# Start-up order of a fused attention and soft-mixture kernel: projection weights second in the transfers, ahead of phi on GpSimd, and 15 dummy products instead of 28

## The chip, the cores and the metric

The kernel runs on all 8 cores of one Trainium2 chip, four cores on each of two dies. The cores do not talk to each other: each works on its own rows of the output and repeats the shared part of the work. The metric is the device time in microseconds of the slowest core. TensorE (PE) multiplies matrices, VectorE (DVE), ScalarE (ACT) and GpSimd (POOL) work element by element, and SyncE (SP) issues the transfers from memory.

## The reference, cut to what matters

```python
xn = layernorm(x)                        # x: 16 x 256 x 128 tokens
y = x + attention(xn) + mixture(xn)

# attention: differential, 16 heads of 64, causal
q, k, v = xn @ Wq, xn @ Wk, xn @ Wv      # each split in two halves of 16 heads
a1, a2 = softmax(mask(q1 k1^T / 8)), softmax(mask(q2 k2^T / 8))
o = (a1 v1 - lam * (a2 v2)) * 0.2        # lam from four small vectors (lq1, lk1, lq2, lk2)
attention = o @ Wo

# mixture: 64 experts of 32 slots
logits = xn @ phi_w^T + phi_b            # 4096 tokens x 2048
D = softmax(logits over slots); C = softmax(logits over experts)
X = clip(D^T xn); X = tanh(layernorm(X)) # 2048 x 128
mixture = C @ (X @ expert_w + expert_b)
```

## The kernel before, in words

Each core owns 512 tokens (4 tiles of 128, `OWN = 4`). For those it computes the attention and the combine side of the mixture; for all 32 token tiles it computes the logits and the dispatch side, since every slot sums over every token. The logits are cut in 4 quarters of 512 columns (`NQ = 4`, `quarter(j)`), so there are `STEPS = 128` pairs of a token tile and a quarter. One loop over the step `n` is written out on each engine in the same order. At step `n` PE makes `logits(n + 2)` early on, ACT and DVE and GpSimd do the softmax over slots of the steps behind it, and PE multiplies the normalised tile into `ps_x` (`dispatch`, L542) five steps later. The attention is cut in 8 units of 4 heads (`NU`), and its pieces are placed in the same loop by hand (`attend`). Each engine works through its list in order; semaphores tie the lists together.

Every large product is made from two-part operands: the value rounded to the fast 32-bit format (the "high" part, made by an ACT copy) and the rest (the "low" part, a subtraction on DVE or GpSimd). `product3` (L164, L165, L166) makes one product of them with three matrix instructions of 512 columns.

What happens before the loop, engine by engine, is what the change touches:

- SP issues the transfers in a fixed order: the own tokens `xn` (L298), the first quarter of phi in two tensors, `phi_raw` (L299) and `phi_last` (L300), then the projection weights of unit 0, `w_raw` (L301), then the small vectors `lq`, then the other quarters of phi (L304, L305), and the rest. Each of the first four is 256 KB.
- DVE and ACT compute the statistics of the own tokens and normalise them: two tiles by ACT (L810), two by DVE (L1203). ACT then makes the high part of the projection weights (`split_projections`, L792), waits for the transposed tokens, copies them twice (L816, L822), makes the high part of phi (L961, which waits for GpSimd's subtraction), loads the table of the exponential, and takes the projections (L859) and the logits (L830) out of PSUM.
- GpSimd sets constants, waits for the statistics, subtracts the last row from the first quarter of phi (`subtract_last_row(0)`, L364) and makes the low part of the projection weights (`split_projections(0)`, L339). The first thing in its loop is `subtract_last_row(1)`, again L364. From then on it does nothing until `phi_low(1)` (L399).
- DVE makes the low parts of the transposed tokens (L1049, L1051) and of the first quarter of phi (L1190).
- PE starts with dummy products on a constant (`warm_up`, L702), transposes the own tokens (L499), does 5 more dummy products, and then works in this order: projection 0, projection 1, logits of step 0, projection 2, logits of step 1, projection 3, logits of step 2. The transposition waits for the normalised tokens (`xn_done`), a projection for the low parts of tokens and weights (`xs_lo`, `a_lo`), the logits for the low part of phi (`phi_lo`).

Of the kernel before, what the change touches and what calls it, by code (L numbers as in the profile page):

```python
# [32 lines left out]
W_QK, W_V, W_O = 2 * G * DH, GV, D  # L33
# [110 lines left out]
def wait(eng, sem, value):  # L144

    if value > 0:
        eng.wait_ge(sem, value)


def f32(ap):  # L150
    return ap.bitcast(F32)
# [17 lines left out]
def build(nc, x, x_own_t, w, lqk, phi_tb, phi_end, expert_w, expert_b, out):  # L169
    with ExitStack() as ctx:  # L170
        def sb(name, shape, dt=F32):
            return ctx.enter_context(nc.sbuf_tensor(name, shape, dt))
# [4 lines left out]
        def sem(name):  # L177
            return ctx.enter_context(nc.semaphore(name))
# [36 lines left out]
        w_raw = sb("w_raw", [P, 2, W_QK + W_V + W_O])  # L215
# [17 lines left out]
        w_in = [sem("w_in0"), sem("w_in1")]  # L233
# [32 lines left out]
        def quarter(j):  # L266
            return slice(j * BK, (j + 1) * BK)

        def columns(g):
            return slice(g * PT, (g + 1) * PT)  # L270

        def raw(u):
            return w_raw[:, u % 2]
# [13 lines left out]
        @block.sync  # L287
        def _(sp):
            def load_weights(u):

                wait(sp, wo_lo, u - 1)
                wait(sp, v_lo, u - 1)
                sp.dma_start(raw(u), w[u]).then_inc(w_in[u % 2], 16)

            def load_experts(c):
                sp.dma_start(ew[c % 2][:], expert_w[c]).then_inc(ew_in[c % 2], 16)

            sp.dma_start(xn[:, 0:OWN, :], x[:, 0:OWN, :]).then_inc(x_in0, 16)  # L298
            sp.dma_start(phi_raw[:, quarter(0)], phi_tb[:, quarter(0)]).then_inc(phi_in[0], 16)  # L299
            sp.dma_start(phi_last[:, quarter(0)], phi_end[:, quarter(0)]).then_inc(phi_in[0], 16)  # L300
            sp.dma_start(w_raw[:, 0, 0:W_QK], w[0, :, 0:W_QK]).then_inc(w_in[0], 16)  # L301
            sp.dma_start(lq, lqk).then_inc(lqk_in, 16)
            for j in range(1, NQ):
                sp.dma_start(phi_raw[:, quarter(j)], phi_tb[:, quarter(j)]).then_inc(phi_in[j], 16)  # L304
                sp.dma_start(phi_last[:, quarter(j)], phi_end[:, quarter(j)]).then_inc(phi_in[j], 16)  # L305
                if j == 1:
                    sp.dma_start(w_raw[:, 0, W_QK:], w[0, :, W_QK:]).then_inc(w_rest_in, 16)
            sp.dma_start(xn[:, OWN:4 * OWN, :], x[:, OWN:4 * OWN, :]).then_inc(x_in1, 16)
            sp.dma_start(xn[:, 4 * OWN:, :], x[:, 4 * OWN:, :]).then_inc(x_in2, 16)

            sp.wait_ge(ones_set, 2)
            for part in xT:
                row = f32(part[D - 1:D, columns(0)]).unsqueeze(1).to_broadcast([1, NXG - 1, PT])
                sp.dma_start(f32(part[D - 1:D, PT:]).rearrange("p (g c) -> p g c", c=PT), row).then_inc(ones_in, 16)
            load_weights(1)
            per_tile = expert_b.rearrange("(t r) h -> r t h", r=QT)
            for r in range(QT):
                sp.dma_start(eb[NP_ * r:NP_ * (r + 1)], per_tile[r].partition_broadcast(NP_)).then_inc(eb_in, 16)

            sp.wait_ge(phi_lo, NQ)  # L320
            for c in range(2):
                load_experts(c)
            for u in range(2, NU):
                load_weights(u)
            sp.wait_ge(xq_mm, 1)
            sp.dma_start(xres, x_own_t).then_inc(xres_in, 16)
            for c in range(2, NQ):

                sp.wait_ge(y_mm, c - 1)
                load_experts(c)  # L330
            sp.wait_ge(res_done, 1)
            sp.dma_start(out, xres).then_inc(out_in, 16)
            sp.wait_ge(out_in, 16)

        @block.gpsimd
        def _(pool):
            def split_projections(u):
                pool.wait_ge(a_hi, u + 1)
                nc.gpsimd.tensor_tensor(a_w[1][:], raw(u)[:, 0:W_QK], f32(a_w[0][:]), ALU.subtract).then_inc(a_lo, 1)  # L339
# [21 lines left out]
            def subtract_last_row(j):  # L361
                pool.wait_ge(phi_in[j], 32)
                part = phi_raw[0:D - 1, quarter(j)]
                nc.gpsimd.tensor_tensor(part, part, phi_last[0:D - 1, quarter(j)], ALU.subtract).then_inc(phi_sub, 1)  # L364
# [87 lines left out]
            nc.gpsimd.memset(power[:], -0.5).then_inc(power_set, 1)  # L452
            pool.wait_ge(power_set, 1)
            pool.wait_ge(ln, NLN)
            subtract_last_row(0)
            split_projections(0)
            for n in range(LAST_STEP):
                for j in range(1, NQ):
                    if n == PHI_SUB_STEP[j]:
# [25 lines left out]
        def _(pe):  # L485
# [9 lines left out]
            def transpose_tokens(g, k):  # L495
                pe.wait_ge(xn_done, OWN * (g + 1))
                to = take_bank(k, (xt_hi, g + 1), (xt_lo, g + 1))
                for i in range(OWN):
                    mm = pe.transpose(to[:, i * P:(i + 1) * P], xn[:, OWN * g + i, :], ident)  # L499
                mm.then_inc(xg_mm, 1)  # L500
# [199 lines left out]
            def warm_up(count):  # L700
                for _ in range(count):
                    pe.matmul(ps_out[:, 0, :].rearrange("p (a b) -> p a b", a=2), mask[:, 0:P],  # L702
                              mask[:].unsqueeze(1).to_broadcast([P, 2, S]), start=True, stop=True)

            pe.wait_ge(s_const, 4)
            warm_up(28)
            transpose_tokens(0, 0)
            warm_up(5)
            for i, k in enumerate((1, 2)):
# [615 lines left out]
```

## Time and profile before

| | before |
|---|---|
| time, median of 3 runs | 394.25 us |
| the three runs | 394.26, 392.63, 394.25 us |
| profiled execution: time | 394.2 us |
| profiled execution: span of the slowest core (core 2) | 392.4 us |
| spans of the other seven cores | 389.6 to 390.4 us |
| PE, DVE, ACT, POOL busy on core 2 | 95%, 83%, 72%, 75% |
| start of the first dummy product | 2.03 us |
| start of the first projection (core 2) | 12.73 us |

A span is counted from the first to the last instruction of one core. The time of the execution lies 1.8 us above the longest span. The profile is of that core, and other cores can be read from the same execution.

### The profile page before, as it was taken

The numbers are of one execution on the slowest core, as the hardware profiler recorded it, in microseconds if no ns is written. First come the engines' busy times: TensorE is split into PE (matmuls) and PEld (weight loads), VectorE is DVE, ScalarE is ACT, GpSimd is POOL, SyncE is SP. The second block draws the span as 40 slices with busy tenths as digits, with TensorE's granted clock in tenths as the row PEclk, the third lists the DMA queues.
The fourth block names the chain that finished last, engine by engine and source line by source line (L and its number), as shares of the span: only waits on it lengthen the run. The fifth ranks groups of instructions, "written<-read, shape, count | busy, mean of one in ns | idle before, by whom it ended". The sixth has DMA issues, their size and how long they took to land.

```text
span 392.4 us, 6621 instructions; the slowest of 8 cores (389.6 to 392.4 us)
## 1 busy us (share of the span) xinstructions
PE 371.1 (95%) x1903; PEld 238.3 (61%) x1903; DVE 324.2 (83%) x856; ACT 282.3 (72%) x740; POOL 293.6 (75%) x299
## 2 busy tenths in 40 slices
PE   7879899899999999999999999999999999999995
PEld 3646466466666655576666666566657666566542
DVE  2398568869999999979996999989887998688941
ACT  2889489498868966697869875896969598636620
POOL 3378756999789969898899879997899676524520
PEclk9999899999999999999999999999999999999999
DMA  7962500001000010001000100002000000500000
GB/s 193 316 139 99 162 2 1 1 3 42 5 2 1 3 47 2 1 0 49 1 3 0 35 14 0 3 0 75 1 3 0 3 0 1 211 7 0 0 2 28
DMA packets 6063, 14.21 MB, mean 36 GB/s; under 512 B 510, under 2 KB 2814, under 8 KB 5388
## 3 DMA queue, kind: packets, MB, share of 16 engines
q1 hardware_dynamic: 6028, 13.79, 11.7%
q8 instruction: 16, 0.26, 0.3%
q14 instruction: 19, 0.16, 0.1%
HBM read 13.50 MB, written 0.26 MB: 35 GB/s over the span
## 4 chain that ended last, share of the span: by engine, by line
PE 50%; DVE 23%; ACT 12%; issue 8%; POOL 6%; DVEq 0%; ACTq 0%; POOLq 0%
PE ps_x L542 15%; PE ps_l L164 5%; PE ps_out L671 4%; PE ps_l L166 4%; PE ps_l L165 4%; DVE dsum L1080 3%; DVE e L1131 3%; DVE gmax L1066 3%; PE ps_a L558 3%; PE ps_o L601 3%; DVE disp L1073 3%; ACT e L880 2%; DVE cstat_by_quarter L1154 2%; PE ps_out L702 2%; PE ps_a L587 2%
## 5 line engine op out<-in xcount | busy, mean ns | idle before, releaser
L406 POOL TENSOR_TENSOR disp<-disp,dinv 128x512 f32<-128x512 f32 x127 | 132.1, 1062 | 38.4 <-DVE dinv L1090 38.2
L542 PE MATMUL ps_x<-disp,xn 128*128 128x512 f32 x256 | 131.6, 598 | 3.4 <-POOL disp L406 3.0
L1080 DVE TENSOR_REDUCE dsum<-disp 128x16 f32<-128x512 f32 x128 | 86.9, 680 | 10.9 <-ACT disp L846 10.7
L846 ACT ACTIVATE disp<-disp 128x512 f32<-128x512 f32 x106 | 66.5, 628 | 17.2 <-POOL disp L357 15.8
L880 ACT ACTIVATE e<-e,neg_max 128x256 f32<-128x256 f32 (+1 forms) x128 | 56.7, 447 | 20.1 <-DVE neg_max L1131 20.0
L164 PE MATMUL ps_l<-phiT,xT 128*128 128x512 f32 x122 | 62.9, 515 | 6.6 <-ACT disp L846 4.0
L357 POOL TENSOR_TENSOR disp<-disp,gmax 128x512 f32<-128x512 f32 x40 | 42.0, 1051 | 23.5 <-DVE gmax L1066 23.4
L542 PEld LDWEIGHTS ps_x<-disp,xn 128*128 128x128 f32 x256 | 47.4, 189 | 17.5 <-POOL disp L406 5.3
L1066 DVE TENSOR_REDUCE gmax<-ps_l 128x16 f32<-128x512 f32 x66 | 44.0, 667 | 7.3 <-PE ps_l L166 7.1
L166 PE MATMUL ps_l<-phiT,xT 128*128 128x512 f32 x122 | 48.2, 395 | 0.0
L165 PE MATMUL ps_l<-phiT,xT 128*128 128x512 f32 x122 | 48.2, 395 | 0.0
L1073 DVE TENSOR_TENSOR disp<-ps_l,gmax 128x512 f32<-128x512 f32 x66 | 45.0, 682 | 0.0
L1131 DVE CUSTOM_DVE_ANT_0 e<-ps_a,mask 128x256 f32<-128x256 f32 (+1 forms) x128 | 38.1, 345 | 3.5 <-PE ps_a L558 3.2
L418 POOL TENSOR_TENSOR comb<-comb,cstat 128x512 f32<-128x512 f32 x32 | 41.0, 1285 | 0.0
L164 PEld LDWEIGHTS ps_l<-phiT,xT 128*128 128x128 f32 x122 | 22.9, 188 | 26.0 <-issue 22.9
L830 ACT ACTIVATE disp<-ps_l 128x512 f32<-128x512 f32 x39 | 23.1, 593 | 12.9 <-PE ps_l L166 12.6
L894 ACT ACTIVATE pT<-ps_a 128x512 f32<-128x512 f32 x48 | 25.2, 605 | 8.2 <-PE ps_a L587 8.2
L558 PEld LDWEIGHTS ps_a<-qk 64*128 64x128 f32 x256 | 21.7, 187 | 13.0 <-issue 8.3
L412 POOL TENSOR_TENSOR e<-e,inv 128x1024 f32<-128x1024 f32 x15 | 28.4, 1896 | 0.0
L1066 DVE TENSOR_REDUCE gmax<-disp 128x16 f32<-128x512 f32 x40 | 27.2, 680 | 1.0 <-ACT disp L830 1.0
L558 PE MATMUL ps_a<-qk 64*128 64x128 f32 (+1 forms) x256 | 26.0, 338 | 0.4 <-ACT pT L894 0.4
L587 PEld LDWEIGHTS ps_a<-ident_r,e 128*128 128x128 f32 x192 | 21.8, 140 | 7.4 <-issue 6.7
(152 smaller groups left out, 700.6 us busy)
## 6 DMA issues: line engine op xcount, KB each, us to landing
w_raw<-w SPq DMA_DIRECT2D x7, 448.0 KB, 3.3
phi_raw<-expert_w SPq DMA_DIRECT2D x2, 1024.0 KB, 6.1
phi_last<-expert_w SPq DMA_DIRECT2D x2, 1024.0 KB, 7.3
phi_raw<-phi_tb SPq DMA_DIRECT2D x4, 256.0 KB, 6.0
phi_last<-phi_end SPq DMA_DIRECT2D x4, 256.0 KB, 7.6
xn<-x SPq DMA_DIRECT2D x1, 1024.0 KB, 12.7
eb<-expert_b SPq DMA_DIRECT2D x4, 256.0 KB, 13.3
xn<-x SPq DMA_DIRECT2D x1, 768.0 KB, 9.4
```

The lines of the kernel that those rows point to most:

```text
L164: pe.matmul(out, w_hi, m_hi, start=start, stop=False, skip_group_check=True)
L165: pe.matmul(out, w_hi, m_lo, start=False, stop=False, skip_group_check=True)
L166: return pe.matmul(out, w_lo, m_hi, start=False, stop=stop, skip_group_check=True)
L406: nc.gpsimd.tensor_tensor(part, part, dinv[:, n % R, :].unsqueeze(2).to_broadcast([P, EB, NP_]), ALU.mult).then_inc(d_norm, 1)
L542: pe.matmul(ps_x[:, 0, :], xn[:, t, :], disp[:, n % R, :], start=opens(n), stop=closes(n)).then_inc(xt_mm, 1)
L558: return pe.matmul(to, queries, keys, start=(i, tile) in ((0, 1), (1, 0), (1, 1)), stop=True, skip_group_check=True)
L846: nc.scalar.activation(part, src, ACT.Exp).then_inc(d_exp, 1)
L880: ins = nc.scalar.activation(dst, dst, ACT.Exp, bias=neg_max[:, c:c + 1], scale=-1.0, accum_out=total[:, c:c + 1])
L1066: nc.vector.tensor_reduce(gmax[:, n % R, :], by_expert(src), AX.X, ALU.max).then_inc(g_done, 1)
L1073: nc.vector.tensor_tensor(by_expert(disp[:, n % R, :]), by_expert(logits_copy(n) if copied(n) else bank(n)), gmax[:, n % R, :].unsqueeze(2 ...
L1080: nc.vector.tensor_reduce(dsum[:, n % R, :], by_expert(disp[:, n % R, :]), AX.X, ALU.add).then_inc(d_sum, 1)
L1131: nc.vector.tensor_tensor_reduce(out=dst, in0=part, in1=here, scale=-1.0, scalar=HIGHEST, op0=ALU.add, op1=ALU.min, accum_out=neg_max[:, c ...
```

## The change

Three edits at the start of the program. The transfer of the projection weights moves from fourth to second place in SP's list. On GpSimd the low part of the projection weights is made before the last row is subtracted from the first quarter of phi. And PE makes 15 dummy products ahead of the transposition of the own tokens, where it made 28.

```diff
             sp.dma_start(xn[:, 0:OWN, :], x[:, 0:OWN, :]).then_inc(x_in0, 16)
+            sp.dma_start(w_raw[:, 0, 0:W_QK], w[0, :, 0:W_QK]).then_inc(w_in[0], 16)
             sp.dma_start(phi_raw[:, quarter(0)], phi_tb[:, quarter(0)]).then_inc(phi_in[0], 16)
             sp.dma_start(phi_last[:, quarter(0)], phi_end[:, quarter(0)]).then_inc(phi_in[0], 16)
-            sp.dma_start(w_raw[:, 0, 0:W_QK], w[0, :, 0:W_QK]).then_inc(w_in[0], 16)
             sp.dma_start(lq, lqk).then_inc(lqk_in, 16)
...
             pool.wait_ge(ln, NLN)
+            split_projections(0)
             subtract_last_row(0)
-            split_projections(0)
...
             pe.wait_ge(s_const, 4)
-            warm_up(28)
+            warm_up(15)
             transpose_tokens(0, 0)
```

## Rows read from the trace of the kernel before

**Rows 1.** Spans of cores, with mean granted clock.
```profile
core 2: 392.4 us, clock 0.996
core 4: 390.2 us, clock 0.996
core 7: 389.6 us, clock 0.996
```

**Rows 2.** Chain that ended last, core 2, 0 to 60: start, us, what.
```profile
2.03 8.85 PE ps_out L702 x28
...
11.35 0.61 ACT xs L816
11.98 0.70 DVE xs L1049
...
12.73 0.50 PE ps_a L164
...
17.23 0.60 ACT qk L859
```

**Rows 3.** Timeline, core 2, 7 to 19: start, us, instruction, [idle before].
```profile
6.96 0.88 ACT L810 ACTIVATE xn<-xn,shift,rstd 128x128 f32<-128x128 f32 x2 [1.03 <-DVE shift L1042]
...
7.48 2.90 PEld L702 LDWEIGHTS ps_out<-mask 128*128 128x128 bf16 x14 [0.20 <-issue]
...
9.07 1.27 POOL L364 TENSOR_TENSOR phi_raw<-phi_raw,phi_last 127x512 f32<-127x512 f32 x1 [5.89 <-DMA phi_last<-phi_end]
...
9.77 0.63 ACT L792 ACTIVATE a_w<-w_raw 128x512 fp32r<-128x512 f32 x1 [1.94 <-DMA w_raw<-w]
10.48 1.27 POOL L339 TENSOR_TENSOR a_w<-w_raw,a_w 128x512 fp32r<-128x512 f32 x1
...
12.52 0.61 ACT L961 ACTIVATE phiT<-phi_raw 128x512 fp32r<-128x512 f32 x1
...
13.25 0.68 DVE L1190 TENSOR_TENSOR phiT<-phi_raw,phiT 128x512 fp32r<-128x512 f32 x1
...
14.22 0.40 PE L164 MATMUL ps_l<-phiT,xT 128*128 128x512 f32 x1
...
18.68 0.64 ACT L961 ACTIVATE phiT<-phi_raw 128x512 fp32r<-128x512 f32 x1
```

**Rows 4.** Timeline, core 4, 6 to 19.
```profile
6.58 0.88 ACT L810 ACTIVATE xn<-xn,shift,rstd 128x128 f32<-128x128 f32 x2 [1.03 <-DVE shift L1042]
...
9.81 0.63 ACT L792 ACTIVATE a_w<-w_raw 128x512 fp32r<-128x512 f32 x1 [2.35 <-DMA w_raw<-w]
...
11.75 1.30 POOL L364 TENSOR_TENSOR phi_raw<-phi_raw,phi_last 127x512 f32<-127x512 f32 x1
...
12.23 1.36 DVE L1190 TENSOR_TENSOR phiT<-phi_raw,phiT 128x512 fp32r<-128x512 f32 x1
...
13.74 0.47 PE L164 MATMUL ps_l<-phiT,xT 128*128 128x512 f32 x1 [0.16 <-DVE phiT L1190]
...
18.26 0.64 ACT L961 ACTIVATE phiT<-phi_raw 128x512 fp32r<-128x512 f32 x1
```

**Rows 5.** Timeline, core 7, 6 to 18.
```profile
6.80 0.88 ACT L810 ACTIVATE xn<-xn,shift,rstd 128x128 f32<-128x128 f32 x2 [1.03 <-DVE shift L1042]
...
7.58 0.61 ACT L792 ACTIVATE a_w<-w_raw 128x512 fp32r<-128x512 f32 x1
...
10.99 1.28 POOL L364 TENSOR_TENSOR phi_raw<-phi_raw,phi_last 127x512 f32<-127x512 f32 x1 [1.46 <-DMA phi_last<-phi_end]
...
13.25 0.40 PE L164 MATMUL ps_l<-phiT,xT 128*128 128x512 f32 x1
...
17.69 0.64 ACT L961 ACTIVATE phiT<-phi_raw 128x512 fp32r<-128x512 f32 x1
```

**Rows 6.** Timeline of PE, core 2, 41 to 44.
```profile
41.30 1.89 PE L542 MATMUL ps_x<-disp,xn 128*128 128x512 f32 x2 [1.88 <-POOL disp L406]
...
43.41 0.63 PE L165 MATMUL ps_out<-phiT,xT 128*128 128x512 f32 x1
43.83 0.63 PE L166 MATMUL ps_out<-phiT,xT 128*128 128x512 f32 x1
```

## The prediction

> **What bounds the kernel now.** I read the view of the cores first. One core sets the time: core 2 needs 392.4 us where core 4 needs 390.2 and core 7 389.6 [rows 1]. The time of that execution, 394.2 us, is 1.8 above its longest span, and equals the median of the runs (394.25) within what can be told; I sum against 394.2. A measurement of this kernel can tell about 0.5% from no change, that is 2 us.
>
> Then the chain of waits, for the stretch that the change touches. On core 2 it runs through the 28 dummy products from 2.03 to 10.88 and only then through the transposition, the two copies of the tokens and the first projection at 12.73 [rows 2]. So the dummies stand on the path. The reader should ask what they keep waiting. In the timeline, ACT's normalisation begins at 6.96 and lasts 0.88, so the tokens are ready at 7.84, and the transposition lies idle behind dummies for about 2.7 us [rows 2, 3].
>
> Does a gain at the start reach the end? Three cores are a natural experiment. ACT's second piece of phi begins at 17.69 on core 7 and at 18.26 on core 4, 0.57 apart; their spans are 0.6 apart. The rest of the program takes 371.9 us on both. On core 2 it begins at 18.68 and leaves 373.7 [rows 1, 3, 4, 5]. A start-up difference is thus kept to the end one for one, and core 2 loses 1.8 more somewhere later. The place is visible: after PE had lain idle 1.88 us before 41.30, its 512-column products start 0.42 apart (43.41, 43.83) [rows 6], where 14 weight loads of dummy products from 7.48 on take 2.90 us, 0.21 each [rows 3]. The first is the 1.2 GHz level, the second the 2.4 GHz one (the column of the granted clock reads 1.00 in both stretches, so the spacing has to be read). Two of the three timed runs are at 394.25 and one at 392.63, 1.6 lower: I read these as runs with and without such a core.
>
> **The change, step by step, on core 2.**
>
> *Fewer dummies.* From 7.48 on the timeline has 14 of the 28 weight loads, so the 14 before them took the 5.45 us from 2.03, some 0.42 each at least [rows 2, 3]. So the fifteenth product is the first of the fast ones and PE would be free at about 7.7. The tokens come at 7.84, and the transposition starts then instead of behind the 28th. The dummy chain ends at 10.88 now; the slot ahead of which it frees is 2.6 us earlier. The first projection, as far as the tokens go, moves from 12.73 to 12.73 - 2.6 = 10.1.
>
> *The weights.* They now land fourth, and ACT waits 1.94 us for them, until 9.77 [rows 3]. In second place they need only be there when ACT has normalised, at 6.96 + 0.8 = 7.75. The bounds: on core 7 they were there without any wait at 7.58 even in fourth place [rows 5]; on cores 2 and 4 the fourth place landed at about 9.8, and on core 2 the third by 9.07 [rows 3, 4]. The second place must lie before the third and by half the bytes of four equal transfers; I take no wait, and keep up to 1 us of wait for the range. ACT then splits at 7.75; GpSimd follows 0.71 after ACT's start (9.77, 10.48), at 8.46, for 1.27 [rows 3], so the low part is there at 9.72, before 10.1. GpSimd sits idle 5.89 us there now [rows 3], which is the cover of this step.
>
> *Phi, which the weights were moved past.* Its two pieces now are third and fourth, so they land when the weights do now: 9.8 on cores 2 and 4. GpSimd is free for it at 9.72. It subtracts for 1.27 until 11.0, and ACT's copy of phi, 12.52 now [rows 3], can begin at 11.05. Behind it on GpSimd stands the same subtraction for the second quarter, from 11.0 to 12.3. Its data came on core 7 only at 10.99 [rows 5], so it is not much later than that. What the copy of phi feeds is DVE's low part, 0.73 after it (12.52, 13.25) [rows 3]: 11.8. That falls inside GpSimd's second subtraction. On core 4 exactly this meeting is seen: GpSimd from 11.75 to 13.05, DVE from 12.23 for 1.36 instead of 0.68, and the logits start at 13.74, that is 0.69 after GpSimd's end [rows 3, 4]. So the logits of step 0 start at 12.3 + 0.65 = 12.95 if DVE is held up, and at 11.8 + 0.68 + 0.1 = 12.6 if not. I take 12.9.
>
> The Trainium skill says of this meeting (SBUF — State Buffer, section "SBUF: two separate sides") that a VectorE instruction with two SBUF inputs and a GpSimd instruction that reads SBUF lock each other out, and whichever starts first keeps the port for its whole length. Core 4's row agrees. By it the sum depends on who comes first: 12.9 with GpSimd first, 12.6 where the second quarter lands after 11.8.
>
> *The sum.* PE's logits start at 14.22 now [rows 3] and at 12.9 after: 1.3 us. From there PE runs without a gap through 12 products to projection 3, which is what ACT's next waiting copy (17.23) and everything behind it hang on [rows 2]. ACT's own chain moves by 12.52 - 11.05 = 1.5, so it does not become the limit. Of the 2.6 us that the dummies free, half is thus spent waiting for phi: that is what is late next. On core 4 the same steps give: ACT split 6.58 + 0.8, GpSimd ready for phi at 9.3, phi there at 9.8, both subtractions done at 12.4, logits at 13.05 for 13.74: 0.7. On core 7: 6.80 + 0.8 + 0.7 + 1.25 = 9.55 for phi, 10.8 for the second quarter, there at 10.99, done at 12.3, logits at 12.95 for 13.25: 0.3 [rows 4, 5]. Without the later clock loss the cores would end near 389.3 to 389.5: core 7 389.3, core 4 389.5. The core that sets the time gains between 0.3 and 1.3. Core 2's own sum is 394.2 - 1.3 = 392.9; as another, less lucky core may be the one that meets the low clock next time, I take 1.1 and say **393.1 us**.
>
> **Rivals.**
>
> *No core meets the low clock later.* PE's idle gap at 39 to 41 us stays, but the clock falls there on one core of the eight; in one of the three timed runs it seems on none. The time is then core 4's 389.5 + 1.8 = 391.3. The change doesn't cause this; it is chance, for the shift of the start by 1 us is no more than what the cores differ by already. 0.2.
>
> *The clock falls in the new gaps (the other side).* Now PE is busy without pause from 2.03 to 12.4. After the change it waits about 0.7 before the projections and from about 11.5 to 12.9 for phi. The gap of 1.88 us with a loss behind it [rows 6] is the nearest case; this one is 1.4 and has 1.4 us of projections ahead of it with another gap in front. If the clock falls, the 12 products from the logits of step 0 on start 0.42 apart and not some 0.21 to 0.22, which costs up to 12 x 0.2 = 2.4 us. On a core without the later loss that gives 389.5 + 2.4 + 1.8 = 393.7, on one with it 392.4 - 1.3 + 2.4 + 1.8 = 395.3, slower than before. It decides from 1.3 / 0.2 = 7 slow products on. For it speaks that the cores' clocks rise at different moments, so one of eight may be caught; against it that the gap is shorter than the one seen. 0.13.
> The Trainium skill's rule bears on it (TensorE: Matmul & The Clock Gate, "Part 1"): half rate is the default and activity releases it, so dummies taken away are activity taken away.
>
> *Phi lands late and takes the gain.* In fourth place phi may be later than the weights were, and the second quarter is at 10.99 or after. From 11.1 on as landing of the first quarter the logits stay where they are: 11.1 + 1.27 + 1.28 + 0.6 = 14.25. The time is 394.0 to 394.3. Against it: four equal transfers in one queue should fill the same time in any order, and the fourth landed by 9.8. 0.12.
>
> **How the numbers follow.** The forecast itself has 0.55, and its own range is 392.6 to 393.9 (1.3 + 0.3 of unblocked DVE down, 0.3 up). The range for 8 in 10 leaves out half of the two ends: from 391.2, the case without a later loss, to 394.8, most of the new-gap case. Faster by over 0.5% means under 392.3: the first rival, and a little of the forecast, 0.22. Slower by over 0.5% means over 396.2: only if several cores' losses add up beyond 2.4, or the shift meets a wait that I don't see, 0.05. The rest, 0.73, is within 0.5%.
>
> **What would show it.** In the changed kernel's timeline: transposition of the tokens just behind the normalisation, at 7.5 to 8.0; ACT's split of the weights right behind its normalisation with no wait for the transfer; GpSimd's L339 ahead of L364, with no idle time between; PE idle some 1.4 us before the logits of step 0, released by the low part of phi; DVE's L1190 lasting 1.2 to 1.4 us. ACT's second piece of phi at 17.2 to 17.6 on all cores, less spread than now, and the span 371.9 above it except on a core that meets the low clock. Wrong would be: spacing of 0.42 between products after 11 us, a wait for phi's transfer of over 0.5 us on GpSimd, or a remainder that is no longer 371.9.

## The result

| | before | after |
|---|---|---|
| ratio of the times, 95% interval | | 0.9975, 0.9963 to 0.9987 |
| undisturbed executions | 394.10 to 394.67 (16 of 20) | 392.86 to 393.78 (6), median 393.2 |
| profiled execution, time | 394.2 us | 393.14 us |
| profiled execution, slowest core | 392.4 us (core 2) | 391.3 us (core 5) |

The change makes the kernel 0.25% faster, 1.0 us of 394.2; 1.1 was forecast (393.1). That is clear of the interval and under the 0.5% that I had taken as visible. In part of the executions the cores of a die run at a lower granted clock whatever the kernel: ratios compare executions without it, "undisturbed" below means without it, and since the second timings of the last four kernels had none without it, their ratios decide nothing.

### The profile page after: what moved, and what is told of

Same layout as the page of the kernel before. It is cut to its first block, busy times and chain, and to the rows that moved or that the text cites. A ratio compares the mean times of both kernels' runs of the same rounds, so it can differ in the third digit from the quotient of the medians.

```text
span 391.3 us, 6595 instructions; the slowest of 8 cores (388.5 to 391.3 us)
## 1 busy us (share of the span) xinstructions
PE 369.3 (94%) x1890; PEld 238.6 (61%) x1890; DVE 325.0 (83%) x856; ACT 282.5 (72%) x740; POOL 293.2 (75%) x299
## 3 DMA queue, kind: packets, MB, share of 16 engines
q1 hardware_dynamic: 6028, 13.79, 12.2%
## 4 chain that ended last, share of the span: by engine, by line
PE 46%; DVE 23%; POOL 10%; ACT 9%; issue 8%; DMA 2%; DVEq 0%; SPq 0%; ACTq 0%; POOLq 0%
PE ps_x L542 14%; PE ps_l L164 5%; POOL disp L406 4%; PE ps_out L671 4%; PE ps_l L166 4%; PE ps_l L165 4%; DVE dsum L1080 3%; PE ps_a L558 3%; DVE e L1131 3%; DVE gmax L1066 3%; PE ps_o L601 3%; DVE disp L1073 2%; DVE cstat_by_quarter L1154 2%; PE ps_a L587 2%; DMA phi_last<-phi_end 2%
## 5 line engine op out<-in xcount | busy, mean ns | idle before, releaser
L164 PE MATMUL ps_l<-phiT,xT 128*128 128x512 f32 x122 | 64.1, 525 | 8.5 <-ACT disp L846 3.9
L166 PE MATMUL ps_l<-phiT,xT 128*128 128x512 f32 x122 | 48.9, 401 | 0.0
L165 PE MATMUL ps_l<-phiT,xT 128*128 128x512 f32 x122 | 48.8, 400 | 0.0
L164 PEld LDWEIGHTS ps_l<-phiT,xT 128*128 128x128 f32 x122 | 23.2, 190 | 28.0 <-issue 24.9
L558 PEld LDWEIGHTS ps_a<-qk 64*128 64x128 f32 x256 | 21.7, 186 | 12.7 <-issue 8.0
L165 PEld LDWEIGHTS ps_l<-phiT,xT 128*128 128x128 f32 x122 | 23.4, 192 | 5.6 <-issue 4.7
L166 PEld LDWEIGHTS ps_l<-phiT,xT 128*128 128x128 f32 x122 | 23.3, 191 | 5.5
```

Of the source, the lines that this page charges most:

```text
L164: pe.matmul(out, w_hi, m_hi, start=start, stop=False, skip_group_check=True)
L165: pe.matmul(out, w_hi, m_lo, start=False, stop=False, skip_group_check=True)
L166: return pe.matmul(out, w_lo, m_hi, start=False, stop=stop, skip_group_check=True)
```

## The profile after, beside the rows of before

The view of the cores: span, mean granted clock. It answers to [rows 1].

```profile
core 1: 388.9 us, clock 0.996
core 2: 390.1 us, clock 0.996
...
core 4: 388.5 us, clock 0.996
core 5: 391.3 us, clock 0.991
```

The median core went from 390.2 to 389.1 us. The slowest is another core than before, and its mean clock is a little lower. Its timeline says why (core 5, 7 to 20; start, us, instruction, idle before):

```profile
7.28 0.61 ACT L792 ACTIVATE a_w<-w_raw 128x512 fp32r<-128x512 f32 x1
7.74 0.60 PE L499 MATMUL ps_a<-ident_r,xn 128*128 128x128 f32 x4
8.08 1.27 POOL L339 TENSOR_TENSOR a_w<-w_raw,a_w 128x512 fp32r<-128x512 f32 x1 [4.91 <-ACT a_w L792]
9.71 1.30 POOL L364 TENSOR_TENSOR phi_raw<-phi_raw,phi_last 127x512 f32<-127x512 f32 x1 [0.36 <-DMA phi_last<-phi_end]
9.75 0.50 PE L164 MATMUL ps_a<-xs,a_w 128*128 128x512 f32 x1 [0.33 <-DVE xs L1049]
...
11.04 0.63 ACT L961 ACTIVATE phiT<-phi_raw 128x512 fp32r<-128x512 f32 x1 [1.41 <-POOL phi_raw L364]
11.50 1.26 POOL L364 TENSOR_TENSOR phi_raw<-phi_raw,phi_last 127x512 f32<-127x512 f32 x1 [0.49 <-DMA phi_last<-phi_end]
11.71 1.60 DVE L1190 TENSOR_TENSOR phiT<-phi_raw,phiT 128x512 fp32r<-128x512 f32 x1 [1.35 <-ACT phiT L961]
13.46 0.47 PE L164 MATMUL ps_l<-phiT,xT 128*128 128x512 f32 x1 [2.04 <-DVE phiT L1190]
...
14.94 0.63 PE L165 MATMUL ps_a<-xs,a_w 128*128 128x512 f32 x1
15.37 0.63 PE L166 MATMUL ps_a<-xs,a_w 128*128 128x512 f32 x1
...
19.52 0.64 ACT L961 ACTIVATE phiT<-phi_raw 128x512 fp32r<-128x512 f32 x1
```

Read it downwards against [rows 3]. The weights are split without a wait at 7.28 (9.77 before). The transposition starts right behind the normalisation, and the first projection at 9.75 (12.73). GpSimd makes the weights' low part first, then waits 0.36 us for phi. DVE's L1190 meets GpSimd's second L364 and takes 1.60 us instead of 0.68. PE then has been idle 2.04 us, and soon its products are 0.43 apart (14.94, 15.37): the 1.2 GHz level, and the granted clock from 14 to 17 us is 0.50. ACT's second piece of phi comes at 19.52, later than on any core of before, and the remainder to the span is 391.3 - 19.5 = 371.8.

Core 1, the same stretch, shows the other order of that meeting:

```profile
11.69 0.69 DVE L1190 TENSOR_TENSOR phiT<-phi_raw,phiT 128x512 fp32r<-128x512 f32 x1 [1.13 <-ACT phiT L961]
12.53 0.47 PE L164 MATMUL ps_l<-phiT,xT 128*128 128x512 f32 x1 [0.91 <-DVE phiT L1190]
12.73 1.30 POOL L364 TENSOR_TENSOR phi_raw<-phi_raw,phi_last 127x512 f32<-127x512 f32 x1 [1.74 <-DMA phi_last<-phi_end]
...
17.03 0.64 ACT L961 ACTIVATE phiT<-phi_raw 128x512 fp32r<-128x512 f32 x1
```

Here the second quarter of phi lands after DVE is through; DVE takes 0.69, the logits start at 12.53, and 388.9 - 17.03 = 371.9. On the eight cores the logits of step 0 start between 12.2 and 13.8 (13.2 to 14.2 before), and the remainder (the span less the start of ACT's second piece of phi) is 371.8 to 371.9 on every one, also on core 5. The fall of the clock near 40 us that cost core 2 its 1.8 us [rows 6] is on no core of this execution.

The granted clock says what became of it. Here are two stretches of the kernel before, core 0 (span 390.1) and then core 2 (span 392.4). The third number from the end of a line is the granted clock.

```profile
core 0: us, PE busy (x) PEld busy (x) DVE busy (x) ACT busy (x) POOL busy (x), PEclk, DMA share, GB/s
27.00:29.00 2.00, 2.00 (x4) 0.83 (x4) 2.00 (x14) 1.79 (x8) 2.00 (x3) 0.50 0.08 23
42.00:44.00 2.00, 2.00 (x20) 1.57 (x18) 0.70 (x3) 1.08 (x2) 2.00 (x3) 1.00 0.87 300
core 2: us, PE busy (x) PEld busy (x) DVE busy (x) ACT busy (x) POOL busy (x), PEclk, DMA share, GB/s
27.00:29.00 2.00, 2.00 (x8) 0.97 (x6) 2.00 (x13) 2.00 (x9) 2.00 (x4) 1.00 0.10 23
42.00:44.00 2.00, 2.00 (x5) 1.16 (x4) 0.94 (x2) 0.00 (x0) 2.00 (x3) 0.50 0.83 324
```

So the clock falls on core 0 too, but earlier, and there it costs nothing. The six kernels with a ratio that counts (before, after and the next four) give 48 cores in their traces: 37 have a fall between 23 and 34 us and a remainder of 371.8 to 372.0, the other 11 have it near 40 us instead and a remainder of 373.3 to 373.7. No core has both and none has neither. A fall near 40 us is thus a fall in the dear one of two places, for about 1.6 us. The number of such cores is 1 before, 0 after, and in the next four kernels 4, 3, 1 and 2. Core 5 above has the fall at the start and the cheap one, which is why its mean clock is 0.991 and that of cores with one fall mostly 0.996.

## The experiments

All ratios are to the kernel before on the same chip. "Cores at or over 391" counts the spans of all undisturbed dies in all executions of a kernel; before has 48 of 184 on the chip of the first four experiments (26%), the changed kernel 23 of 88 in its own runs (26%). The share is the same, the kind is not: all 48 of before have a mean clock of 0.996, as core 2 has with its one fall, while 15 of the 23 have 0.990 or 0.991, as core 5 has with two (a cheap fall of twice the length lowers the mean as much, but the two cores in these traces that have only that end at 389.2 and 389.6). And they end sooner: the slowest core of an execution is at 392.2 to 392.5 in 21 of 22 of before and at 391.1 to 392.0 in the six of the changed kernel.

### Is each part enough alone?

Dummies alone (order of before):

```diff
-            warm_up(28)
+            warm_up(15)
```

> The kernel before with 15 dummy products in place of 28 and nothing else: phi stays second and third in the transfers, and GpSimd subtracts for phi before it splits the weights. Theory A (the dummies are the only thing that stood on the path, the order of weights and phi matters only where a transfer is late): on cores where the fourth transfer lands at about 7.5 us the logits of step 0 start near 11.7, on cores where it lands at 9.8 near 13.3 to 13.7; the slowest core moves by 0.5 to 0.9 us, ratio 0.998 to 0.9985. Theory B (the weights must be moved for the dummies' time to be of use): the projections wait for the weights on most cores and the time stays within 0.1% of before, ratio 0.999 to 1.000.

Measured: 1.0005 (0.9991 to 1.0019), 29 of 88 cores at or over 391. Cores on which the weights land early start the logits of step 0 the earliest of all kernels here (11.14 on core 4; 11.69 and 11.83 on cores 0 and 3, with spans of 388.0 and 388.1). The late ones lose it again. Core 2 of this kernel, span 391.7:

```profile
10.12 0.63 ACT L792 ACTIVATE a_w<-w_raw 128x512 fp32r<-128x512 f32 x1 [2.56 <-DMA w_raw<-w]
10.83 1.27 POOL L339 TENSOR_TENSOR a_w<-w_raw,a_w 128x512 fp32r<-128x512 f32 x1
...
12.25 0.47 PE L164 MATMUL ps_a<-xs,a_w 128*128 128x512 f32 x1 [2.89 <-POOL a_w L339]
...
14.28 0.63 PE L164 MATMUL ps_l<-phiT,xT 128*128 128x512 f32 x1
14.70 0.63 PE L165 MATMUL ps_l<-phiT,xT 128*128 128x512 f32 x1
```

PE waits 2.89 us for the weights, and its clock falls soon after they are there, from 13.03 us on. Cores 5 and 6 have the same fall, and core 6, the slowest at 392.6, has the one near 40 us besides. Theory B's number came out, by theory A's mechanism (early cores at 11.1 to 11.8, late ones at 12.7 to 14.3) with falls of the clock behind it that neither had: the order of the weights is what turns the dummies' time into a gain on the slowest core.

Order alone (28 dummies kept):

> The changed order of transfers and of GpSimd, with the 28 dummy products kept. Theory A: nothing is gained, since the first projection stays behind the dummies at 12 to 12.7 us, and the logits of step 0 start as before at 13.6 to 14.2; ratio 0.999 to 1.001. Theory B: the earlier weights by themselves are worth a part of the change, ratio 0.998 or less. With the dummies kept there is no idle gap ahead of the logits, so no core should show a fall of the clock between 11 and 17 us.

Measured: 0.9999 (0.9991 to 1.0008): nothing, as theory A had it. Its spans are worth a look. Three cores end at 392.1 to 392.5 and five at 389.7 to 389.9. Core 5 of it:

```profile
7.97 2.72 PEld L702 LDWEIGHTS ps_out<-mask 128*128 128x128 bf16 x13 [0.28 <-issue]
...
11.03 0.60 PE L499 MATMUL ps_a<-ident_r,xn 128*128 128x128 f32 x4
...
14.54 0.40 PE L164 MATMUL ps_l<-phiT,xT 128*128 128x512 f32 x1
...
41.59 1.54 PE L542 MATMUL ps_x<-disp,xn 128*128 128x512 f32 x2 [1.86 <-POOL disp L406]
...
43.36 0.63 PE L165 MATMUL ps_out<-phiT,xT 128*128 128x512 f32 x1
43.79 0.63 PE L166 MATMUL ps_out<-phiT,xT 128*128 128x512 f32 x1
```

and core 0 of it:

```profile
5.82 3.77 PEld L702 LDWEIGHTS ps_out<-mask 128*128 128x128 bf16 x18 [0.25 <-issue]
```

With 28 dummies the moment at which the clock rises sets when they end: 13 of them are left at 7.97 on core 5, 18 at 5.82 on core 0. The three cores on which it rises latest (7.13, 7.51, 7.97; the others 5.41 to 6.18) start the logits last, 14.15 to 14.54 for 13.38 to 13.58, and the same three meet the fall near 40 us. Both losses fall on one core, as on core 2 of before, where it rose at 7.48 [rows 3]. With 15 dummies the late rise costs the start little: on cores 1 and 4 of the changed kernel the first fast products are those from 8.27 and 8.31 on, behind all 15, and the first projection is at 9.95 and 9.99, where the others have 9.63 to 9.86. So the core that sets the time gains more than the typical one, unless something new catches it.

### The transfers' part

The changed kernel with GpSimd's second subtraction held back (below), once with the transfers as changed and once with phi ahead of the weights again:

```diff
             sp.dma_start(xn[:, 0:OWN, :], x[:, 0:OWN, :]).then_inc(x_in0, 16)
-            sp.dma_start(w_raw[:, 0, 0:W_QK], w[0, :, 0:W_QK]).then_inc(w_in[0], 16)
...
+            sp.dma_start(w_raw[:, 0, 0:W_QK], w[0, :, 0:W_QK]).then_inc(w_in[0], 16)
             sp.dma_start(lq, lqk).then_inc(lqk_in, 16)
```

> The changed kernel with the second-quarter subtraction held back, but the transfers in the order of before (phi second and third, weights fourth); GpSimd's order and the 15 dummies stay as changed. If the place in the transfers matters, ACT waits for the weights on the cores where the fourth transfer lands at 8.3 to 9.8, and the logits of step 0 start at 12.1 to 12.9 on early cores but 13.2 to 14.3 on late ones, with the clock falling in the longer gap on some: ratio 0.998 to 1.000. If only GpSimd's order matters, ratio 0.995 as with the new order of transfers.

> The changed kernel with the second-quarter subtraction held back and the transfers in the order of before, timed again. On the undisturbed die before, two of four cores started the logits of step 0 at 14.5 and 14.7 and ended at 391.4 and 391.6. The slowest of eight should be such a core or one with a later loss: 393.0 to 394.3, ratio 0.997 to 1.000, where the same kernel with the weights second had 0.995.

Measured: in the first timing 10 of 28 undisturbed cores ended at or over 391, up to 393.8, and there is no ratio. The second gave 1.0015 (0.9989 to 1.0042), one of the ratios that decide nothing. The trace of the first is clearer. Core 6 of it:

```profile
9.88 0.63 ACT L794 ACTIVATE a_w<-w_raw 128x512 fp32r<-128x512 f32 x1 [2.46 <-DMA w_raw<-w]
...
12.11 0.47 PE L164 MATMUL ps_a<-xs,a_w 128*128 128x512 f32 x1 [2.69 <-POOL a_w L339]
...
14.74 0.47 PE L164 MATMUL ps_l<-phiT,xT 128*128 128x512 f32 x1 [1.00 <-DVE phiT L1192]
```

Two of the four undisturbed cores start the logits at 14.50 and 14.74, two at 12.62 and 13.02, according to when the weights land. With the weights second and the same wait on GpSimd all eight lie between 12.10 and 12.83 on the chip of the first four experiments (the run without the meeting, below), and between 12.27 and 12.69 on this one, with a guard at step 9 besides. The place in the transfers matters.

### The two losses of the new gap

A guard of dummies in the gap:

```diff
                 project(0, i, k)
+            warm_up(4)
             logits(0)
```

> The changed kernel with 4 more dummy products (some 0.9 us) between the second projection and the logits of step 0, where PE now lies idle for 0.6 to 2 us. Theory C (the fall of the clock in this gap, seen on one core of the profiled execution, takes part of the gain): no core shows products 0.43 us apart between 12 and 17 us, cores 1.5 to 2 us above the others get rarer, ratio 0.994 to 0.996. Theory D (the fall is a rare accident and the gap is all that counts): the dummies change nothing or cost the 0.3 us by which they outlast the shortest gaps, ratio 0.997 to 0.999.

Measured: 0.9964 (0.9950 to 0.9978), in 3 undisturbed executions (392.38 to 392.90); 7 of 44 cores at or over 391. No core of the profiled execution has slow products between 12 and 17 us. Its slowest traced core, at 390.6, is one with the fall near 40 us (remainder 373.5). The direction is theory C's, the size lies between the two, and the interval overlaps that of the changed kernel: not settled by this run alone.

The meeting of GpSimd and VectorE avoided:

```diff
                     if n == PHI_SUB_STEP[j]:
+                        if j == 1:
+                            pool.wait_ge(phi_lo, 1)
                         subtract_last_row(j)
```

> The changed kernel, with GpSimd's subtraction for the second quarter of phi held back until VectorE has made the low part of the first quarter. If the meeting of the two costs what the rows say, VectorE's L1190 takes 0.69 us on every core (1.25 to 1.64 on four of eight cores of the changed kernel), the logits of step 0 start 0.5 to 0.9 us earlier on those cores, and the time falls by 0.2 to 0.6 us against the changed kernel, ratio 0.996 to 0.997. The rival: the slowest core is one whose clock fell, and a gap shorter by 0.8 us does not prevent it; then the slowest core gains nothing, ratio 0.9975.

Measured: 0.9949 (0.9937 to 0.9961), 391.98 to 392.31 in all five executions; none of 40 cores at or over 391. The interval lies wholly below that of the changed kernel, if only just. Core 0 of it, span 390.2:

```profile
11.46 0.69 DVE L1192 TENSOR_TENSOR phiT<-phi_raw,phiT 128x512 fp32r<-128x512 f32 x1 [1.19 <-ACT phiT L963]
12.23 1.29 POOL L364 TENSOR_TENSOR phi_raw<-phi_raw,phi_last 127x512 f32<-127x512 f32 x1 [1.47 <-DVE phiT L1192]
12.30 0.47 PE L164 MATMUL ps_l<-phiT,xT 128*128 128x512 f32 x1 [0.96 <-DVE phiT L1192]
...
16.82 0.64 ACT L963 ACTIVATE phiT<-phi_raw 128x512 fp32r<-128x512 f32 x1
...
39.43 1.12 PE L544 MATMUL ps_x<-disp,xn 128*128 128x512 f32 x2 [1.87 <-POOL disp L406]
...
40.90 0.63 PE L166 MATMUL ps_out<-phiT,xT 128*128 128x512 f32 x1
41.32 0.63 PE L528 MATMUL ps_l<-gneg,ident_r 128*128 128x512 f32 x1
```

More came than the 0.2 to 0.6 us expected, some 1.0, since two things go with one wait: DVE's 0.9 us, and, with a gap of 0.96 us in place of 2.04, the fall of the clock behind it, which is on none of the eight cores. How much is due to each is not measured apart. The rival, that a shorter gap would not prevent the fall, so that the slowest core gains nothing, did not come true.

The last three rows show what sets the time now: the fall near 40 us, on a core that starts early. It is on cores 0 and 6 of the trace (390.2 and 390.1, remainders 373.4 and 373.5), and the 40 cores fall into two groups, 29 at 388.4 to 389.3 and 11 at 390.0 to 390.5. The limit of 391 hides the second group, since these cores start earlier than those of before.

### The loss near 40 us, and better versions

Six dummies in the gap of step 9, written to `ps_o`, which is unused until step 12:

```diff
+                if n == 9:
+                    warm_up(6, ps_o)
                 if n < EARLY:
                     dispatch(n - LAG)
```

On the kernel before:

> The kernel before, with 6 dummy products (1.3 us at the high clock) written to a bank of PSUM that is unused until step 12, in step 9 ahead of the dispatch product, where PE lies idle 1.5 to 1.9 us near 40 us. Start-up untouched. If the 1.6 us of the slowest core of before (and of the runs at 394.2) are the fall of the clock in that gap, no core shows products 0.43 us apart between 40 and 45 us, the rest after ACT's second piece of phi is 371.9 on every core, and the time is 392.2 to 392.6, ratio 0.995 to 0.996. If the loss has another cause or the dummies delay the path, the ratio is 0.999 to 1.001.

> The kernel before with 6 dummy products in step 9, timed again, since on the first chip no execution was free of the low clock of a whole die. On that chip's undisturbed die the four cores ended at 389.7 to 390.4 with no slow products near 40 us. If the 394.2 of before is the fall in that gap, now 392.2 to 392.6, ratio 0.995 to 0.996; if not, 0.999 to 1.001.

Measured in the first timing: all 20 undisturbed cores ended at 389.4 to 390.8, where before has 3 of 24 at or over 391 on that chip, up to 392.5. The second, 1.0005 (0.9982 to 1.0027), decides nothing. 20 cores are few against 3 of 24, and the trace is no test of the guard, since all four undisturbed cores of it have their fall near 27 us, where it is cheap. Better evidence is the mean clock: six of the 20 cores have 0.999, where core 5 of the next kernel, with no fall at all, has the same, and end at 390.5 to 390.8; of before on the chip of the first four experiments 4 of 184 have that.

With both the wait on GpSimd and this guard, and then with the third projection moved into the gap ahead of the logits:

```diff
-            logits(0)
             project(0, 2, 0)
+            logits(0)
```

> The changed kernel, with the second-quarter subtraction held back (as in the run without the port meeting) and the 6 dummy products in step 9. Both losses away: every core between 388.5 and 389.5, time 390.6 to 391.2, ratio 0.991 to 0.9925. If the fall of the clock in the start-up gap is still common, some cores stay at 390.5 and the ratio is 0.994 to 0.995.

> The changed kernel with the second-quarter subtraction held back and the 6 dummy products in step 9, timed again. On the undisturbed die before: 388.8 to 389.2. Both losses away: 390.6 to 391.2, ratio 0.991 to 0.9925; if the fall in the start-up gap still catches a core, 392.3, ratio 0.995.

> The same as the run beside it, and the third projection moved ahead of the logits of step 0, so that PE works in the gap in which it waits for phi. ACT idles 0.49 us ahead of its last projection copy, so at most that is gained beyond it: logits of step 0 at the same time, projection 3 ended 0.7 us earlier, ratio 0.9895 to 0.9915. If ACT is the limit there already, no difference.

> The same with the third projection ahead of the logits of step 0, timed again. On the undisturbed die before: 388.3 to 389.0. 390.2 to 390.8, ratio 0.990 to 0.9915; if ACT is the limit, as the run beside it.

Measured in the first timing: 28 undisturbed cores at 388.5 to 390.4, median 389.1, 22 of them within the 388.5 to 389.5 expected; with the projection moved 40 cores at 388.1 to 389.9, median 388.4. The second gave 0.9968 (0.9941 to 0.9994) and 0.9959 (0.9938 to 0.9980), which decide nothing. Core 5 of the first of the two kernels (span 388.8) shows the guard at work: the granted clock from 24 to 46 us, and the gap at step 9.

```profile
24.00:46.00 22.00, 19.76 (x93) 12.56 (x93) 17.21 (x63) 16.99 (x46) 19.85 (x24) 1.00 0.60 149
...
39.47 1.12 PE L544 MATMUL ps_x<-disp,xn 128*128 128x512 f32 x2 [0.57 <-POOL disp L406]
```

No fall near 26 us and none near 40, and a remainder of 371.9, as on cores with the cheap fall, which is what makes it free; core 7 is the same with 372.0. None of the 48 cores without the guard has this. So the guard is seen to work on two cores of a trace, not in a ratio. Core 6 of the last kernel, span 389.0:

```profile
11.79 0.40 PE L166 MATMUL ps_a<-xs,a_w 128*128 128x512 f32 x1
...
12.45 0.47 PE L164 MATMUL ps_l<-phiT,xT 128*128 128x512 f32 x1 [0.26 <-DVE phiT L1194]
...
16.34 0.68 ACT L965 ACTIVATE phiT<-phi_raw 128x512 fp32r<-128x512 f32 x1
...
24.00:30.00 6.00, 5.82 (x13) 3.99 (x14) 5.80 (x34) 4.44 (x17) 4.61 (x6) 0.50 0.57 99
```

Useful work fills the gap: PE is idle 0.26 us, and ACT reaches its second piece of phi 3.9 us after the logits start, where it took 4.5 (12.53 to 17.03 above). The gain of 0.7 on the median core is a little over the 0.49 expected. This core has a remainder of 372.7, not 371.9: its clock stays at the low level for six microseconds from 24 on (last row), the cheap fall at twice its length, and that is no longer free. The 390.2 to 390.8 us expected for the whole kernel was not measured, as no execution was undisturbed on all cores; the fastest version with such a time is the one with the wait alone, 392.07 (median of five).

## Why the prediction was right or wrong

**Dummies on the path: right.** Transposition at 7.6 to 8.0 on all cores, as forecast; first projection 9.63 to 9.99, forecast 10.1. The 10.1 was 0.2 late by the rows of before: core 2's transposition starts at 10.71, 2.02 ahead of its projection, and 7.84 + 2.02 is 9.86. The order-only run shows that nothing is gained while they stand.

**Weights: right.** No wait on any core. Forecast from the third and fourth landing, and the run with the old order of transfers shows the wait come back.

**Phi is late next: right, with a spread I had not given.** GpSimd starts on phi at 9.4 to 10.16 for a forecast of 9.72. The logits of step 0 start at 12.2 to 13.8 for a forecast of 12.9. The error in the term is the landing of the second quarter: taken as 11.0 from one core [rows 5], it was 11.3 to 12.7 on seven of them. Where it came before DVE, DVE took 1.25 to 1.64; where after, 0.69. By the Trainium skill (SBUF — State Buffer, "SBUF: two separate sides") whichever of the two instructions starts first keeps the port that they share for its whole length. The trace agrees in both orders: on cores 4 and 6 DVE came first, and GpSimd's subtraction took 1.40 and 1.43 instead of 1.28.

**One for one to the end: right.** Remainder 371.8 to 372.0 on the 37 cores with the fall in the cheap place, 373.3 to 373.7 on the 11 with it near 40 us.

**Which core sets the time: wrong.** The likeliest case had the slowest core lose its 1.8 us near 40 us as before. In the profiled execution none did. The rival to which I gave 0.13, the fall of the clock in the new gap, is what set the time there, and it is common: it is on the profiled execution's core 5 and, behind the wait for the weights, on three cores of the dummies-alone run. By the mean clock the slowest core is of this kind in four of the six undisturbed executions; in the other two it has 0.996, one fall, as a core with the fall near 40 us would. Its price was mis-sized too: 2.4 us as an upper bound, measured 19.52 - 13.46 = 6.1 for 4.5 us, 1.6, since the clock was back after some eight slow products. I had called a gap of 1.4 us shorter than the dangerous one; it was 2.04 on this core, through the term above. So the 393.1 was met by luck, with one term of the sum replaced by another of like size: a core at 389.7 plus 1.6 instead of one at 389.5 plus 1.8. Of the signs named as wrong two came: products 0.42 to 0.43 apart after 11 us (core 5), and a wait of GpSimd for phi of over 0.5 us (0.61 on core 2). And ACT's second piece of phi was to start at 17.2 to 17.6 on all cores, less spread than before; it starts at 16.74 to 19.52, more spread.

**Why the slowest core gains at all: missed.** I took the fall near 40 us as chance, independent of the start. In before and in the order-only run it sits on the cores on which the clock rose latest, which with 28 dummies are also the last to start. With 15 dummies the two part: in the dummies-alone run the core that starts the logits first of all, core 4 at 11.14, has the fall near 40 us (remainder 373.6) and ends at 389.2, and in the run without the meeting core 6 has it, which starts first there at 12.10. Such a core ends under one that starts late and falls. Why a core has its fall in the one place or the other stays open.

**A misread column.** The prediction says that the granted clock reads 1.00 in both of its stretches. From 42 to 44 us on core 2 it reads 0.50 (above). Read in time, this column would have shown the cheap fall near 26 us on the seven other cores, and that the loss near 40 us is one of two places and not an accident of one core.

## What to carry to other kernels

When dummy work is cut at a start, follow what the freed time runs into: here the slowest core kept 1.0 of 2.6 us, because the next input was late, because two engines that had met on one core of eight now met on four, and because the new gap let the clock fall. Put one cheap wait where two engines collide and move useful work into the gap, before adding dummies again. With eight cores the slowest one counts, so compare the spans of cores and what their remainders have in common, not one core with itself. And look at the clock on the fast cores too: the same fall can be free in one place and cost 1.6 us in another.

## What the runs showed of the hardware

- Idle time of TensorE alone does not decide on the fall of its clock: on core 5 of the changed kernel it fell behind a gap of 2.04 us, on core 2 a gap of 2.42 us left it up.
- The same start-up products run 0.43 us apart, the 1.2 GHz level, until 5.41 on core 2 and until 7.97 on core 5 of the same execution (order-only run).
- In six kernels each of 48 traced cores has one fall of the granted clock to 0.50 between 23 and 47 us, either before 34 us, with a remainder of 371.8 to 372.0, or near 40 us, with 373.3 to 373.7.
- A subtraction of 512 columns on VectorE and one on GpSimd, both reading SBUF, hold each other up, in either order: 0.69 against up to 1.64 us for VectorE behind GpSimd, 1.28 against 1.43 for GpSimd behind VectorE.
